# Bounds of the experts' choice: ten rounds of seven candidates on two 15-bit halves, instead of fifteen rounds of three

**Trace summary.** One profiled execution on the slowest core, in us unless ns is written; L12 is line 12 of the kernel. 1 busy time (PEld: TensorE's weight loads), 2 busy tenths in 40 slices (PEclk: granted clock), 3 DMA queues, 4 the chain that ended last, 5 costly groups with the idle time before them and its releaser, 6 DMA issues. The chain is left out here.

```text
span 1012.0 us, 16390 instructions
## 1 busy us (share of the span) xinstructions
PE 844.4 (83%) x6080; PEld 461.5 (46%) x6080; DVE 657.9 (65%) x1504; ACT 454.5 (45%) x572; POOL 320.2 (32%) x466
## 2 busy tenths in 40 slices
PE   6766989989989979989978978883018999999996
PEld 5532444434444434434434534342014777666664
DVE  6848597678687786696794795544876644544441
ACT  2426566765557756466666567641002111222210
POOL 3612433421533512244432212100005443343222
PEclk9859999999999999999999999996557999999998
DMA  4000000000200002200002102002902443442111
GB/s 146 22 1 1 22 2 20 2 1 2 63 15 8 1 15 72 64 1 1 2 1 86 42 1 86 1 22 77 383 3 65 116 105 61 119 115 32 22 21 21
DMA packets 34851, 46.51 MB, mean 46 GB/s; under 512 B 2184, under 2 KB 30928, under 8 KB 34640
## 3 DMA queue, kind: packets, MB, share of 16 engines
q1 hardware_dynamic: 28624, 36.89, 10.9%
q0 software_dynamic: 6144, 8.52, 5.1%
HBM read 32.69 MB, written 12.72 MB: 45 GB/s over the span
## 5 line engine op out<-in xcount | busy, mean ns | idle before, releaser
L937 ACT ACTIVATE p_buf<-ps 128x1024 f32<-128x1024 f32 x288 | 279.4, 1023 | 173.6 <-PE ps L410 154.8
L776 POOL TENSOR_SCALAR_AFFINE_SELECT p_buf<-p_buf 128x512 f32<-128x512 f32 x128 | 98.3, 792 | 325.1 <-ACT p_buf L937 237.6
L410 PE MATMUL ps<-qx,kd 32*128 32x512 f32 (+3 forms) x1280 | 134.0, 511 | 32.4 <-DVE p_buf L1273 12.9
L438 PE MATMUL ps<-p_buf,vv 128*17 128x512 f32 (+3 forms) x1664 | 152.7, 468 | 4.9 <-DVE p_buf L1273 2.7
L2105 ACT ACTIVATE h_t<-ps,b_t 128x512 f32<-128x512 f32 x64 | 44.0, 687 | 237.5 <-PE ps L2045 237.5
L1273 DVE SCALAR_TENSOR_TENSOR p_buf<-ps,p_buf 128x1024 f32<-128x1024 f32 x64 | 78.3, 1223 | 87.3 <-PE ps L432 46.0
L2055 PE MATMUL ps<-w_sb,h_t 128*128 128x256 f32 x512 | 112.5, 380 | 0.8 <-ACT h_t L2105 0.8
L2045 PE MATMUL ps<-tok_t,w_sb 128*128 128x512 f32 x256 | 113.1, 600 | 0.0
L2055 PEld LDWEIGHTS ps<-w_sb,h_t 128*128 128x128 f32 x512 | 96.6, 190 | 15.3 <-ACT h_t L2105 1.6
L410 PEld LDWEIGHTS ps<-qx,kd 32*128 32x128 f32 x1280 | 56.7, 188 | 98.7 <-issue 94.3
L354 PE MATMUL ps<-w_t,h_t 128*128 128x512 f32 (+1 forms) x224 | 78.5, 494 | 9.0 <-DVE p_buf L1273 5.2
(11 more groups left out here) (288 smaller groups left out, 1247.9 us busy)
## 6 DMA issues: line engine op xcount, KB each, us to landing
w_sb<-in_L_ffn_w_dram SPq DMA_DIRECT2D x16, 1024.0 KB, 8.4
h_table<-xr SPq DMA_DIRECT2D x3, 1056.0 KB, 4.6
x_in<-in_L_attn_x_dram SPq DMA_DIRECT2D x6, 512.0 KB, 4.0
out_dram<-xr SPq DMA_DIRECT2D x3, 1024.0 KB, 5.2
xr<-in_L_attn_x_dram SPq DMA_DIRECT2D x3, 1024.0 KB, 5.7
h_table<-xr SPq DMA_DIRECT2D x2, 528.0 KB, 3.4
xr<-in_L_attn_x_dram SPq DMA_DIRECT2D x2, 512.0 KB, 5.3
p_buf<-in_L_wmod_dram SPq DMA_DIRECT2D x1, 1024.0 KB, 8.5
```

The lines of the kernel that those rows point to most:

```text
L410: m = pe.matmul(o, key, qx[r, par, t0:t0 + w], start=True, stop=not run)
L438: m = pe.matmul(ps[32 * h:32 * h + HD + 1, 6, o:o + w], vv[:, (gi // NG) % 2, i, HG * (gi % NG) + h, :], p_of(gi, u)[:, h, lo:lo + w], sta ...
L776: m = pool.affine_select(p, p, [[0, HG], [1, P]], ALU.is_ge, 0.0, base=0, channel_multiplier=-1)
L937: act.activation(p_of(gi, u)[:, 2 * a:2 * a + 2, :], buf(w), ACT.Exp, scale=0.25).then_inc(free_of(w)[0], 1)
```

**Timings so far.**

- Time, median of 3 runs (lowest to highest): 1011.04 us (1010.74 to 1011.15)
- The profiled execution's own time / its span: 1013.74 us / 1012.0 us
- Busy: TensorE / VectorE / ScalarE / GpSimd: 844.4 / 657.9 / 454.5 / 320.2 us
- 705.0 to 744.4 us (the search), VectorE busy: 31.30 of 39.40 us
- the same stretch, TensorE busy / ScalarE busy: 3.83 us / 0.61 us
- the same stretch, granted TensorE clock: 0.50
- 790 us to the end, TensorE busy / granted clock: 212.68 of 222.00 us / 0.99

**Task.**

```python
x = x + ga * attention(layernorm(x) * (1 + ca) + sa)          # 4 x 1024 x 256
h = layernorm(x) * (1 + cb) + sb
xf = h.reshape(-1, 256)                                        # 4096 tokens
scores = softmax(xf @ router_w + router_b)                     # 4096 x 8
G, idx = jax.lax.top_k(scores.T, 512)                          # per expert
toks = xf[idx]
h1 = relu(einsum('ekh,ehf->ekf', toks, w1) + b1[:, None, :])   # 8 x 512 x 1024
eo = einsum('ekf,efh->ekh', h1, w2) + b2[:, None, :]
y = zeros_like(xf).at[idx.reshape(-1)].add((eo * G[..., None]).reshape(-1, 256))
x = x + gb * y
```

**Modification.** The 30 bits are kept as two halves of 15 bits, each as a float32 number: first the upper half is searched in five rounds of three bits, then the lower half in five more, on a key that is (upper - bound) + lower. Seven candidates are counted in each round: four by VectorE (is_ge with a sum), three by ScalarE as a sum of signs (Sign of key plus a bias, with an accumulated output). The sum of signs is compared with 2 * 512 - 4096. The next candidates come from one table of steps by one operation behind the comparison. The tables are filled by GpSimd behind the attention loop instead of ahead of it. VectorE also makes the halves (a bit mask and a conversion each), and the marks of the chosen tokens compare the final key instead of the gate.

```diff
--- before.py
+++ after.py
@@ -26,6 +26,8 @@
 CC = CAP // P
 ROW = D + E
 BIG = 1.0e30
+RND = 10
+HALF_BITS = 15
 TAKEN = -3.0e38
 EPS = 1e-5
 
@@ -57,8 +59,10 @@
         iota_hi = sb("iota_hi", [P, 16], BF16)
         p_col = sb("p_col", [P, 1])
         tile_no = sb("tile_no", [P, NTALL], BF16)
-        bit_u = sb("bit_u", [P, 15, 3], U32)
-        bit_f = sb("bit_f", [P, 15])
+        from_base = sb("from_base", [P, RND, 8])
+        by_step = sb("by_step", [P, RND, 8])
+        sides = sb("sides", [P, 8])
+        need = sb("need", [P, 7])
 
         bad_f = sb("bad_f", [1, 1], I32)
         probs = sb("probs", [P, NTALL, E])
@@ -837,10 +841,6 @@
                 first_rstd(0, 1)
                 for t in range(NT):
                     keep(0, t)
-                for k in range(15):
-                    for m in range(3):
-                        pool.memset(bit_u[:, k, m:m + 1], (m + 1) << (28 - 2 * k))
-                    pool.memset(bit_f[:, k:k + 1], float(1 << (28 - 2 * k)))
                 for gi in range(GA):
                     b, g = divmod(gi, NG)
                     pre, post = b + 1 < B, b > 0
@@ -873,6 +873,22 @@
                     tri(gi, 8)
                     if g == 0:
                         stage(gi + 3)
+                for r in range(RND):
+                    unit = float(1 << HALF_BITS) if r < RND // 2 else 1.0
+                    size = unit * (1 << (HALF_BITS - 3 - 3 * (r % (RND // 2))))
+                    for j in range(1, 5):
+                        pool.memset(from_base[:, r, j - 1:j], size * j)
+                    for j in range(5, 8):
+                        pool.memset(from_base[:, r, j - 1:j], unit / 2 - size * j)
+                    pool.memset(by_step[:, r, 0:4], size)
+                    pool.memset(by_step[:, r, 4:7], -size)
+                    pool.memset(by_step[:, r, 7:8], size)
+                pool.memset(from_base[:, :, 7:8], 0.0)
+                pool.memset(sides[:, :], 1.0)
+                pool.memset(need[:, 0:4], float(CAP))
+                pool.memset(need[:, 4:7], float(2 * CAP - N))
+                pool.drain()
+                pool.memset(sides[:, 4:7], -1.0)
                 pool.wait_ge(s_const, 2)
                 pool.affine_select(before_e[:, :], same_e[:, :], [[1, P]], ALU.is_gt, 0.0, base=0,
                                    channel_multiplier=-1)
@@ -1904,16 +1920,19 @@
         w1_sb = sb("w1_sb", [P, WB, KD, DFF])
         w2_sb = sb("w2_sb", [P, WB, FO, D])
         gate_q = sb("gate_q", [P, 2, P])
-        junk = sb("junk", [P, 3, 2 * P], BF16)
-        reach = sb("reach", [P, 3])
+        junk = sb("junk", [P, 4, 2 * P], BF16)
+        junk_a = sb("junk_a", [P, 3, 2 * P], BF16)
+        bits = sb("bits", [P, 2, 2 * P], U32)
+        upper = sb("upper", [P, 2 * P])
+        lower = sb("lower", [P, 2 * P])
+        key = sb("key", [P, 2 * P])
+        reach = sb("reach", [P, 7])
         reached = sb("reached", [P, 1])
         zeros = sb("zeros", [P, P])
         same_b = sb("same_b", [P, P], BF16)
-        thr = sb("thr", [P, 1], U32)
-        cand = sb("cand", [P, 3], U32)
-        nxt = sb("nxt", [P, 3], U32)
-        step_u = sb("step_u", [P, 1], U32)
-        cnt = sb("cnt", [P, 3], BF16)
+        cand = sb("cand", [P, 8])
+        nxt = sb("nxt", [P, 8])
+        cnt = sb("cnt", [P, 7], BF16)
         held = sb("held", [P, 4])
         begun = sb("begun", [P, 4])
         start4 = sb("start4", [P, 4])
@@ -1936,6 +1955,7 @@
         h1_t = sb("h1_t", [P, FO, CAP])
         eo = sb("eo", [P, 2, D])
         ctr = sb("ctr", [P, 2, CC, D])
+        s_cand, s_cnt_a, s_split, s_key = sem("s_cand"), sem("s_cnt_a"), sem("s_split"), sem("s_key")
         s_gT, s_gq, s_cnt, s_tot = sem("s_gT"), sem("s_gq"), sem("s_cnt"), sem("s_tot")
         s_held, s_off, s_sel, s_slT, s_oh, s_ids, s_idx = (sem(n) for n in (
             "s_held", "s_off", "s_sel", "s_slT", "s_oh", "s_ids", "s_idx"))
@@ -2062,9 +2082,10 @@
                 m.then_inc(s_gT, 1)
                 pe.wait_ge(s_b1in, 16)
                 pe.transpose(ps[:, 1, 0:E * FO], b1_nat[:, :], ident[0:E * FO, 0:E * FO]).then_inc(s_b1T, 1)
-                for k in range(15):
-                    pe.wait_ge(s_cnt, k + 1)
-                    pe.matmul(ps[:, 2, 0:3], same_b[:, :], cnt[:, :], start=True, stop=True).then_inc(s_tot, 1)
+                for r in range(RND):
+                    pe.wait_ge(s_cnt, r + 1)
+                    pe.wait_ge(s_cnt_a, r + 1)
+                    pe.matmul(ps[:, 2, 0:7], same_b[:, :], cnt[:, :], start=True, stop=True).then_inc(s_tot, 1)
                 pe.wait_ge(s_held, 1)
                 pe.matmul(ps[:, 3, 0:4], before_e[:, :], held[:, :], start=True, stop=False)
                 pe.wait_ge(s_held, 2)
@@ -2093,9 +2114,27 @@
 
             @blk.scalar
             def _(act):
+                def counts_above(r):
+                    if r == 0:
+                        act.wait_ge(s_split, 1)
+                    if r == RND // 2:
+                        act.wait_ge(s_key, 1)
+                    if r % (RND // 2):
+                        act.wait_ge(s_cand, r - r // (RND // 2))
+                    keys = upper if r < RND // 2 else key
+                    biases = from_base[:, r, :] if r % (RND // 2) == 0 else cand[:, :]
+                    with nc.allow_low_precision("even sums of up to 256 signs"):
+                        for m in range(3):
+                            act.activation(junk_a[:, m, :], keys[:, :], ACT.Sign, bias=biases[:, 4 + m:5 + m],
+                                           accum_out=cnt[:, 4 + m:5 + m])
+                    act.drain().then_inc(s_cnt_a, 1)
+
+                act.activation(junk_a[:, 0, 0:1], ones_f[:, 0:1], ACT.Sign)
                 act.wait_ge(s_gT, 1)
                 act.activation(gate_q[:, :, :], ps[:, 0, 0:2 * P].rearrange("p (a b) -> p a b", a=2),
                                ACT.Copy).then_inc(s_gq, 1)
+                for r in range(RND):
+                    counts_above(r)
                 act.wait_ge(s_b1T, 1)
                 act.activation(b1_t[:, :], ps[:, 1, 0:E * FO], ACT.Copy)
                 act.drain().then_inc(s_b1, 1)
@@ -2180,37 +2219,67 @@
                         dve.scalar_tensor_tensor(ctr[:, e % 2, q, :], eo[:, q % 2, :], tok[:, e, q, D + e:D + e + 1],
                                                  gbk[:, e % 2, q, :], ALU.mult, ALU.mult).then_inc(s_ctr, 1)
 
-                dve.memset(thr[:, :], 0)
+                def upper_bits():
+                    dve.tensor_scalar(bits[:, 0, :], gate_q[:, :, :].rearrange("p a b -> p (a b)").bitcast(U32),
+                                      ((1 << HALF_BITS) - 1) << HALF_BITS, None, ALU.bitwise_and)
+                    dve.drain()
+                    dve.tensor_copy(upper[:, :], bits[:, 0, :])
+                    dve.drain().then_inc(s_split, 1)
+
+                def lower_bits():
+                    dve.tensor_scalar(bits[:, 1, :], gate_q[:, :, :].rearrange("p a b -> p (a b)").bitcast(U32),
+                                      (1 << HALF_BITS) - 1, None, ALU.bitwise_and)
+
+                def lower_values():
+                    dve.tensor_copy(lower[:, :], bits[:, 1, :])
+
+                def search_round(r):
+                    first, last = r % (RND // 2) == 0, r % (RND // 2) == RND // 2 - 1
+                    keys = upper if r < RND // 2 else key
+                    now = from_base[:, r, :] if first else cand[:, :]
+                    for m in range(4):
+                        dve.tensor_scalar(junk[:, m, :], keys[:, :], now[:, m:m + 1], None, ALU.is_ge,
+                                          ALU.add, accum_out=cnt[:, m:m + 1])
+                    dve.drain().then_inc(s_cnt, 1)
+                    if r == 0:
+                        lower_bits()
+                    if r == 1:
+                        lower_values()
+                    tab = None if last else from_base[:, r + 1, :]
+                    if first:
+                        dve.tensor_copy(nxt[:, :], tab)
+                    elif not last:
+                        dve.scalar_tensor_tensor(nxt[:, :], sides[:, :], now[:, 7:8], tab, ALU.mult, ALU.add)
+                    dve.wait_ge(s_tot, r + 1)
+                    dve.scalar_tensor_tensor(reach[:, :], ps[:, 2, 0:7], 1.0, need[:, :], ALU.mult, ALU.is_ge,
+                                             accum_out=reached[:, :])
+                    dve.drain()
+                    if last:
+                        dve.scalar_tensor_tensor(cand[:, 7:8], by_step[:, r, 7:8], reached[:, :], now[:, 7:8], ALU.mult, ALU.add)
+                        dve.drain()
+                    else:
+                        dve.scalar_tensor_tensor(cand[:, :], by_step[:, r, :], reached[:, :], nxt[:, :], ALU.mult, ALU.add)
+                        dve.drain().then_inc(s_cand, 1)
+
+                def keys_of_lower():
```

(38 more changed lines are left out.)

**Effect.** Faster: a run takes 1.0% less time than it did.

| | before | after |
|---|---|---|
| Time, median of 4 runs each (lowest to highest) | 1011.1 us (1010.74 to 1013.76) | 1001.67 us (1000.55 to 1003.46) |
| Profiled execution, its own time / its span | 1013.74 / 1012.0 us | 1003.46 / 1001.8 us |
| Gates' eviction (ScalarE) to the first mark of chosen tokens | 38.44 us | 28.59 us |
| First mark to the start of the last scatter | 263.06 us | 262.92 us |

The ratio of the runs is 0.9896 with a 95% interval of 0.9876 to 0.9915: 1.0% faster, and the medians are 9.4 us apart. The two profiled executions are 10.28 us apart in their own times (1013.74 and 1003.46 us), and 9.85 us of that lie in one stretch. From the eviction of the gates (706.00 us before, 705.71 us after) to the first mark (744.44 us, 734.30 us) the kernel needs 9.85 us less (28.59 instead of 38.44 us); behind it the two differ by 0.14 us, and ahead of it by 0.29 us.

A forecast was written before the change was run, and what follows sets the result against it. The serial search between attention and experts was taken to bound that stretch: 36.9 us removed, less 25.0 for new rounds, 1.0 for ScalarE and 1.1 for halves and key, saves 9.8 us. Forecast 1001.3 us, range 999.3 to 1003.8.

The forecast's parts named there:

- ScalarE ending last: In the search rounds, ScalarE may finish after VectorE by up to 0.2 us, 1 us over the search on average.
- fifteen rounds removed: Search between attention and experts: the 15 old rounds of 2.46 us each go, 36.9 us in all.
- ten rounds added, by VectorE's chain: Search between attention and experts: ten new rounds of 2.50 us each, 25.0 us, if ScalarE keeps pace.
- halves and key, less preparation moved: Masks, conversions and key add about 1.5 us, less 0.4 us of preparation now ahead of the gates: 1.1 us.
- the search is a serial chain whose length reaches the end: Between attention and experts nothing else runs, so what the search saves should reach the end nearly whole.
- ScalarE's three counts are nearly free: ScalarE's three activations run beside VectorE's four counts, 0.5 to 0.65 us each, 1.5 to 2.0 us with handing over.
- a round would take 2.50 us: Each search round: 2.46 us, plus 0.40 for a fourth count, less 0.28 (separate step) and about 0.08 (bound's update).
- the step left out: VectorE's separate step in each search round, 0.28 us from its start to that of the candidates, goes.
- the 0.08 us that were to be won behind the candidates: On VectorE in each search round, the update of the bound behind the candidates goes, saving about 0.08 us.
- Sign might need a table: Rival: Sign needs another table load of 1.28 us, and about 1 us of it delays the gates' eviction; 15%.
- GpSimd's fills fill its idle time and harm nothing: Ahead of the last norm's root, a hundred fills about fill GpSimd's 3.70 us of idle time; cost 0 to 0.3 us.
- it might get slower, 1019 us: Search: ScalarE's summed activations take 1.2 us each, a round 4.3 us, the search 43 us; chance of slower 0.02.

**Why the prediction was right.**

The forecast was 1001.3 us and the measured median 1001.67 us. The kernel became 9.4 us faster because the search for the experts' bounds, a chain of dependent rounds between VectorE and TensorE that nothing overlaps, went from fifteen rounds of 2.46 us to ten of 2.62 us, and nearly all of that reached the end: from the eviction of the gates to the first use of the bound it took 28.59 instead of 38.44 us, 9.85 us less, and everything behind differed by 0.14 us. The mechanism was as told. Two terms of the sum were mis-sized, by about 1 us each, and cancelled: ten rounds cost 1.2 us more than forecast, and the 1.0 us set aside for ScalarE ending last cost nothing. That the sum came out at 9.8 us to the tenth is luck to that extent.

| Term, us | predicted | measured |
|---|---|---|
| fifteen rounds removed | -36.9 | -37.5 (15 x 2.46, plus 0.6 of gaps between instructions in two rounds) |
| ten rounds added, by VectorE's chain | +25.0 (2.50 each) | +26.2 (2.62 each) |
| ScalarE ending last | +1.0 | 0 |
| halves and key, less preparation moved | +1.1 | +1.1 (0.35 ahead of the first count, 0.55 for the key, 0.23 in the two rounds that hold the lower half's mask and conversion) |
| gap between instructions in one round | 0 | +0.4 |
| sum (the stretch measured as a whole: -9.85) | -9.8 | -9.8 |

**That the search is a serial chain whose length reaches the end.** Right. With the first round made twice more the stretch grew by 5.18 us and the median by 6.05 us.

**That ScalarE's three counts are nearly free.** Right, and more so than said. VectorE's fourth count ends 0.19 us after ScalarE's third, and TensorE was released by VectorE in all ten rounds; the prediction gave 1.0 us to ScalarE ending last. It had estimated 0.5 to 0.65 us for a summed activation, and 0.49 us from one to the next was measured. The Trainium skill, page "ScalarE: Activation LUTs", section "What ACT_TABLE_LOAD costs", gives about 280 ns plus 0.833 ns an element for an activation with a pointer as bias, by which an estimate for 256 elements is 493 ns; the trace agrees, with a mean duration of 497 ns. With four counts on ScalarE and three on VectorE the stretch grew by 3.06 us, and with all seven on VectorE by 12.0 us, so that the kernel was slower than the one before (ratio 1.0030). This is the main finding: three bits a round pay only because a second engine counts beside the first.

**That a round would take 2.50 us.** This is the term that was off: +0.40 us for the fourth count was right, -0.28 us for the step left out was right, but the 0.08 us that were to be won behind the candidates were not: the distance from the candidates to the next count, by the forecast 0.25 us, came out at 0.37 us, and these 0.12 us are the whole miss of a round. Taking the update of the bound out of that place in the kernel before did shorten the distance from the candidates to the next count, from 0.33 to 0.26 us, so the old price was well read. The new operation costs more: it multiplies by a per-partition value and adds a tensor (0.23 us instead of 0.16), and the drain behind it now signals ScalarE. Made as a plain addition it came down from 0.37 to 0.30 us to the next count; without the signal, in a kernel where VectorE counts alone, from 0.36 to 0.32 us. Together, 0.06 to 0.07 us for the form and 0.04 to 0.05 us for the signal, they account for the 0.11 us between 0.26 and 0.37 us. The prediction priced what was removed from a row and what replaced it by the same row, though it was another operation with another duty.

**What the new form brings by itself.** The prediction gave it no price of its own. The same halves, key and step with two bits in each of sixteen rounds, all on VectorE, gave a stretch of 37.46 us and a time equal to the kernel before within its interval (ratio 1.0005, 0.9997 to 1.0014). So the form as a whole brought 0.98 of the 9.85 us, and the third bit, counted by ScalarE, the other 8.87 us. The step left out is worth about 0.25 us a round (2.46 to 2.21 us), 2.5 us in ten rounds by an estimate from these two figures; with two bits a round the sixteenth round and the halves ate it.

**That Sign might need a table.** It was given 15%, and it did not: one load of 1.28 us stands in the trace, as before.

**That GpSimd's fills fill its idle time and harm nothing.** Right. The last norm's root began 0.30 us behind the start of the variance's write; with the fills back ahead of attention it was 0.26 us, as in the kernel before. So they cost 0.04 us there, within the forecast 0 to 0.3 us.

**That it might get slower, 1019 us.** This was the case of activations of 1.2 us each, which did not occur (0.49 us). Its own figures, a search of 43 instead of 36.9 us and 1.1 us for halves and key, add up to 1018.2 us, not 1019.

What stays open: the sixteen-round kernel's stretch is 0.98 us shorter than that of the kernel before, but its median on the same chip is 1.0 us above it. The part ahead of the search varies by more than that: two kernels with the same instructions up to the search, sixteen rounds with and without the signal to ScalarE, reached it at 703.42 and 705.96 us. No run here was made to hold it still.

**What to carry to other kernels.**

When a search or reduction goes round by round between two engines, price one round from first instruction to first instruction, and split it into work and hand-over: here 1.6 us of counting and 1.0 us of hand-over. More work a round pays where a second engine can carry the addition while the first is busy (+0.40 us on VectorE for one bit more instead of +1.60), and the best division is the one at which the later of the two ends earliest; test it by moving one unit either way. Price the operation that replaces another by its own form and duties (pointer, signal), not by the row of the one that goes.

**What the runs showed of the hardware.**

- A count with a sum on VectorE (compare 128x256, add up) keeps its pace of 0.40 us, and its duration of 0.47 to 0.48 us, with 16-bit integers as with float32, while the mask and the conversion of the same 256 elements without a sum had a duration of 0.29 us each. The Trainium skill, page "VectorE: DVE Perf Modes", section "The perf-mode tier table (the rule you actually need)", gives tensor_scalar a doubled rate for float32 in SBUF and a fourfold one for bf16. The form with a sum showed no gain from the narrower type here; bf16 input was not run.
- A drain that carries a signal costs VectorE 0.04 to 0.05 us more than one that carries none (candidates to next count 0.36 and 0.32 us, a round 2.21 and 2.16 us).
- TensorE's granted clock rose from its lower level behind the search when three matmuls of 512 columns a round and six at three places were added (0.77 over 733 to 747 us), and the chain from the first mark to the first expert's first matmul gained 0.09 us of 23.33 us.
- The traces of all kernels reached the gates' eviction between 703.42 and 706.97 us. These two lines are the stretch from 60 to 80 us, of the kernel before, which reached it at 706.00 us, and of the sixteen-round kernel, which reached it at 703.42 us (columns as above):

```profile
60.00:80.00 20.00, 14.44 (x100) 6.54 (x104) 8.42 (x15) 8.26 (x12) 2.09 (x4) 0.64 0.00 1
```

```profile
60.00:80.00 20.00, 14.10 (x128) 6.57 (x128) 10.70 (x27) 10.20 (x14) 3.08 (x5) 0.81 0.00 1
```

  The mean granted clock was higher in the second (0.81 against 0.64), and the trace has more matmuls there (128 against 100). This was not tied to the change. The sixteen-round kernel without the signal, which has the same instructions up to the search as the one with it, had 0.64 and arrived at 705.96 us; the kernel before with its bound updated behind the counts, the same as the kernel before up to the search, had 0.79 and arrived at 703.60 us. Yet the clock of this one stretch does not settle the arrival: the changed kernel had 0.65 in one trace and 0.75 in another and arrived at 705.71 and 705.60 us. So these differences arise ahead of the search and are as large as the effects that are looked for behind it, which is why the small ones above are read from the stage; what makes the single times spread is not shown.
